# The exponential moved ahead of the transposition in a two-layer attention and expert kernel

## The diff under test

The exponential is taken before the transposition, by ScalarE, in place on the 128x256 scores, with the negated row maximum as bias. VectorE makes that negation, 128x2 in each slot, after a wait for its own row maxima. Both subtractions (ScalarE's and GpSimd's) go. After the transposition ScalarE copies the turned weights from PSUM to SBUF. Each wait follows its data: the transposition waits for the exponential and the copy of two units before, the product with the values for the copy. GpSimd waits for no slot any more.

```diff
@@ -1096,6 +1096,7 @@
         sc = [sbm(f"sc{j}", [P, BANK]) for j in range(4)]
         pt = [sbm(f"pt{j}", [P, BANK]) for j in range(2 * HG)]
         rmx = sbm("rmx", [P, 4 * QT])
+        nmx = sbm("nmx", [P, 4 * QT])
         ot = sbm("ot", [P, S])
         rz = sbm("rz", [P, QT * HG])
         at = sbm("at", [P, QT * D])
@@ -1106,8 +1107,8 @@
         yx = [sbm(f"yx{i}", [P, 2 * D]) for i in range(TPB)]
 
         S_BANK, T_BANK, G_BANKS, U_BANK, misc = bank[0:2], bank[2:4], bank[4:6], bank[6], bank[7]
-        scores, scored_max, subbed = sem("m_scores"), sem("m_scored_max"), sem("m_subtracted")
-        turned, exped = sem("m_turned"), sem("m_exp")
+        scores, row_max, scored_max, exped = sem("m_scores"), sem("m_row_max"), sem("m_scored_max"), sem("m_exp")
+        turned, p_copied = sem("m_turned"), sem("m_p_copied")
         misc_full, misc_free = sem("m_misc_full"), sem("m_misc_free")
         gu_full, tanh_done, h_done = sem("m_gu"), sem("m_tanh"), sem("m_h")
         hT_full, hT_copied, yx_full, yx_copied = sem("m_hT"), sem("m_hT_copied"), sem("m_yx"), sem("m_yx_copied")
@@ -1265,8 +1266,8 @@
 
                 def turn(n, s):
                     u = (s - LAG) % UNITS
-                    pe.wait_ge(subbed, n * UNITS + s - LAG + 1 + EARLY)
-                    pe.wait_ge(exped, n * UNITS + s - LAG - 1 + EARLY)
+                    pe.wait_ge(exped, n * UNITS + s - LAG + 1 + EARLY)
+                    pe.wait_ge(p_copied, n * UNITS + s - LAG - 1 + EARLY)
                     for i in range(QT):
                         for c in range(2):
                             mm = pe.transpose(T_BANK[u % 2][:, c * S + i * P:c * S + (i + 1) * P],
@@ -1274,7 +1275,7 @@
                     mm.then_inc(turned, 1)
 
                 def values(m, g, j):
-                    pe.wait_ge(exped, m * UNITS + (g + 1) * HG + EARLY)
+                    pe.wait_ge(p_copied, m * UNITS + (g + 1) * HG + EARLY)
                     for c in range(2):
                         for i in range(HG):
                             mm = pe.matmul(misc[i * VW:(i + 1) * VW, 0:S],
@@ -1374,19 +1375,19 @@
                     act.wait_ge(hT_full, tile(n, i) + 1)
                     act.activation(hT[:, :], g_bank(i, j)[:, :], ACT.Copy).then_inc(hT_copied, 1)
 
-                def exp(n, s):
+                def copy_p(n, s):
                     u = (s - LAG) % UNITS
                     act.wait_ge(turned, n * UNITS + s - LAG + 1 + EARLY)
-                    act.activation(pt[u % (2 * HG)][:, :], T_BANK[u % 2][:, :], ACT.Exp, scale=-1.0).then_inc(exped, 1)
-
-                def subtract(n, s):
+                    act.activation(pt[u % (2 * HG)][:, :], T_BANK[u % 2][:, :], ACT.Copy).then_inc(p_copied, 1)
+
+                def exp(n, s):
 
                     act.wait_ge(scored_max, n * UNITS + s + 1 + EARLY)
                     for i in range(QT):
                         q = (s % 4) * QT + i
                         ins = act.activation(sc[s % 4][:, i * S:(i + 1) * S], sc[s % 4][:, i * S:(i + 1) * S],
-                                             ACT.Identity, scale=-1.0, bias=rmx[:, q:q + 1])
-                    ins.then_inc(subbed, 1)
+                                             ACT.Exp, bias=nmx[:, q:q + 1])
+                    ins.then_inc(exped, 1)
 
                 def body(n, j, kind):
                     tiles = kind == MOE
@@ -1402,25 +1403,21 @@
                             elif op == "hT":
                                 hidden_T(n, i, j)
                         if s >= LAG or not first:
-                            exp(n, s)
-                        if not tiles:
-                            subtract(n, s)
+                            copy_p(n, s)
+                        exp(n, s)
                         if s == 2:
                             split_a(n + 1)
                         if s == 4:
                             split_b(n + 1)
 
-                def after_tiles():
-                    act.wait_ge(subbed, (FREE + MB) * UNITS + EARLY)
-
                 act.sem_inc(exped, EARLY)
-                act.sem_inc(subbed, EARLY)
+                act.sem_inc(p_copied, EARLY)
                 evacuate("nT", 0)
                 split_a(0)
                 split_b(0)
-                batches(act, body, lambda: None, after_tiles)
+                batches(act, body, lambda: None, lambda: None)
                 for s in range(LAG):
-                    exp(NB, s)
+                    copy_p(NB, s)
                 for op in ("pv3", "aT"):
                     evacuate(op, use(NB, op))
 
@@ -1539,7 +1536,10 @@
                             ins = dve.tensor_tensor_reduce(sc[s % 4][:, i * S:(i + 1) * S], S_BANK[s % 2][:, i * S:(i + 1) * S],
                                                            decay[:, i * S:(i + 1) * S], 1.0, -3.0e38,
                                                            ALU.mult, ALU.max, rmx[:, q:q + 1])
-                        ins.then_inc(scored_max, 1)
+                        ins.then_inc(row_max, 1)
+                        dve.wait_ge(row_max, n * UNITS + s + 1)
+                        q = (s % 4) * QT
+                        dve.tensor_scalar(nmx[:, q:q + QT], rmx[:, q:q + QT], -1.0, None, ALU.mult).then_inc(scored_max, 1)
                         if tiles:
                             for op, i in TILE_OPS.get(s - 1, []):
                                 if op == "gu":
@@ -1585,13 +1585,6 @@
                     tiles = kind == MOE
                     if tiles:
                         for s in range(UNITS):
-                            pool.wait_ge(scored_max, n * UNITS + s + 1 + EARLY)
-                            pool.sem_inc(pool_passed, 1)
-                            for i in range(QT):
-                                q = (s % 4) * QT + i
-                                ins = pool.tensor_scalar(sc[s % 4][:, i * S:(i + 1) * S], sc[s % 4][:, i * S:(i + 1) * S],
-                                                         -1.0, rmx[:, q:q + 1], ALU.mult, ALU.add)
-                            ins.then_inc(subbed, 1)
                             for op, i in TILE_OPS.get(s - 1, []):
                                 if op == "yx":
                                     next_rows(n, i)
@@ -1614,7 +1607,6 @@
                 for e in range(NE):
                     pool.indirect_dma_start(x_rows[:, :], bass.IndirectOffsetOnAxis(ap=padrow_i[:, e:e + 1], axis=0),
                                             zero_tile, None).then_inc(scattered, 16)
-                pool.wait_ge(subbed, FREE * UNITS + EARLY)
                 pool.wait_ge(scattered, (2 * NT + NE) * 16)
                 for i in range(NX):
                     load_rows(pool, i, i)
```

## The computation

```python
scores = jnp.einsum('bhsd,bhtd->bhst', q, k) / jnp.sqrt(D)
decay = jnp.exp(-jnp.abs(distance_decay[0]) * dist)
scores = scores * decay
attn = jax.nn.softmax(scores, axis=-1)
out = jnp.einsum('bhst,bhtd->bhsd', attn, v)
out = out.transpose(0, 2, 1, 3).reshape(b, s, e)
return out @ out_w.T + out_b
# experts, of each token's two:
h = g * jax.nn.sigmoid(g) * u
out = out + h @ Wdown[e].T * weights[:, e:e + 1]
```

## Where the time went without the edit

| | before |
|---|---|
| median of three runs | 2026.94 us |
| span of the profiled execution | 2026.3 us |
| PE busy | 1504.3 us (74%) |
| DVE busy | 1382.0 us (68%) |
| ACT busy | 865.4 us (43%) |
| POOL busy | 937.3 us (46%) |

### Its profile

The page is one execution under the profiler, slowest core; times in us unless marked ns, Lnnn a source line. Parts: engine busy times, 40 slices in busy tenths (PEclk is TensorE's granted clock), DMA queues, the critical chain, the costliest instruction groups (busy, mean ns, idle before and its releaser), DMA issues.

```text
span 2026.3 us, 39750 instructions
## 1 busy us (share of the span) xinstructions
PE 1504.3 (74%) x9869; PEld 1077.5 (53%) x9870; DVE 1382.0 (68%) x4563; ACT 865.4 (43%) x1865; POOL 937.3 (46%) x1421
## 2 busy tenths in 40 slices
PE   2548565656546177789999999999999999897665
PEld 1437344544345055456666666666666666665443
DVE  7879899999956455556665666666566566665665
ACT  2432322322223077844444444444444444445664
POOL 1433444454410577644444444444444444445776
PEclk9769777777865588989999999999999999999877
DMA  3000000000030234422233222332223332223544
GB/s 103 0 0 0 1 0 0 0 0 0 0 117 17 48 89 86 93 46 44 48 53 49 45 42 39 56 50 46 43 39 54 48 50 45 39 50 67 100 111 95
DMA packets 105319, 91.84 MB, mean 45 GB/s; under 512 B 13392, under 2 KB 92048, under 8 KB 104832
## 3 DMA queue, kind: packets, MB, share of 16 engines
q1 hardware_dynamic: 92192, 64.15, 18.3%
q0 software_dynamic: 13024, 26.70, 5.0%
HBM read 55.60 MB, written 35.19 MB: 45 GB/s over the span
## 4 chain that ended last, share of the span: by engine, by line
PE 36%; POOL 10%; issue 9%; DVE 8%; DMA 3%; DVEq 1%; ACT 0%; POOLq 0%; ACTq 0%
PE bank L1249 13%; POOL moe_x_rows L1612 6%; PE bank L1272 5%; PE bank L1280 5%; PE bank L1259 4%; PE bank L1311 3%; PE bank L1254 3%; DVE sc L1539 3%; DMA wum<-moe_y_rows,back 2%; DVE hh L1467 2%; POOL wgm L1636 1%; POOL wum L1636 1%; DVE qk L1434 1%; DVE rz L1496 1%; PE bank L1299 1%
## 5 line engine op out<-in xcount | busy, mean ns | idle before, releaser
L1539 DVE CUSTOM_DVE_ANT_0 sc<-bank,decay 128x256 f32<-128x256 f32 x1024 | 392.1, 421 | 390.5 <-PE bank L1311 374.5
L1592 POOL TENSOR_SCALAR sc<-sc,rmx 128x256 f32<-128x256 f32 x736 | 356.4, 494 | 484.4 <-DVE rmx L1539 482.0
L1380 ACT ACTIVATE pt<-bank 128x512 f32<-128x512 f32 x512 | 304.4, 595 | 247.3 <-PE bank L1272 232.8
L1272 PE MATMUL bank<-ident,sc 128*128 128x128 f32 x2048 | 323.8, 282 | 13.5 <-ACT sc L1387 13.5
L1272 PEld LDWEIGHTS bank<-ident,sc 128*128 128x128 f32 x2048 | 249.7, 145 | 32.1 <-ACT sc L1387 23.8
L1311 PE MATMUL bank<-kst,qst 96*128 96x256 bf16 x1024 | 204.7, 282 | 44.0 <-DMA kst<-qk_parts 37.8
L1311 PEld LDWEIGHTS bank<-kst,qst 96*128 96x128 bf16 x1024 | 99.4, 101 | 154.2 <-issue 112.5
L1371 ACT ACTIVATE hh<-bank 128x512 f32<-128x512 f32 x138 | 82.6, 599 | 221.5 <-PE bank L1249 221.5
L1280 PE MATMUL bank<-pt,va 128*32 128x256 f32 x2048 | 141.7, 395 | 39.0 <-DVE qk L1434 26.3
L1249 PE MATMUL bank<-wgm,yx 128*128 x276 | 155.7, 647 | 18.4 <-issue 8.6
L1387 ACT ACTIVATE sc<-sc,rmx 128x256 f32<-128x256 f32 x288 | 130.1, 501 | 74.9 <-DVE rmx L1539 73.6
(11 more groups left out here) (258 smaller groups left out, 2776.5 us busy)
## 6 DMA issues: line engine op xcount, KB each, us to landing
qk_parts<-qkp SPq DMA_DIRECT2D x33, 384.0 KB
qst<-qk_parts SPq DMA_DIRECT2D x198, 64.0 KB
kst<-qk_parts SPq DMA_DIRECT2D x198, 64.0 KB
xr<-moe_x_rows POOLq DMA_DIRECT2D x143, 64.0 KB, 2.1
moe_y_rows<-yx SPq DMA_DIRECT2D x138, 64.0 KB, 4.0
out_dram<-x SPq DMA_DIRECT2D x4, 896.0 KB
wgm<-in_w_gate_t_dram SPq DMA_DIRECT2D x1, 2048.0 KB, 9.4
wum<-in_w_up_t_dram SPq DMA_DIRECT2D x1, 2048.0 KB, 13.8
```

The costliest lines, as they stand in the source:

```text
L1272: mm = pe.transpose(T_BANK[u % 2][:, c * S + i * P:c * S + (i + 1) * P], sc[u % 4][:, i * S + c * P:i * S + (c + 1) * P], ident[:, :])
L1380: act.activation(pt[u % (2 * HG)][:, :], T_BANK[u % 2][:, :], ACT.Exp, scale=-1.0).then_inc(exped, 1)
L1539: ins = dve.tensor_tensor_reduce(sc[s % 4][:, i * S:(i + 1) * S], S_BANK[s % 2][:, i * S:(i + 1) * S], decay[:, i * S:(i + 1) * S], 1.0, - ...
L1592: ins = pool.tensor_scalar(sc[s % 4][:, i * S:(i + 1) * S], sc[s % 4][:, i * S:(i + 1) * S], -1.0, rmx[:, q:q + 1], ALU.mult, ALU.add)
```

## A guess before measuring

TensorE was taken to bound the stretch with tiles. Later VectorE results (14 to 20 us, a third back from slack), a few us from ScalarE's queue and 0 to 3 us elsewhere made about 13 us more: 2040 us, range 2024 to 2070.

## Measured

The edit cost 3.2% of the run time.

The changed kernel takes 2090.98 us (median of four runs, 2088.46 to 2092.39) where the kernel before takes 2027.06 us in the same sessions. The ratio is 1.0316, 95% interval 1.0301 to 1.0331: 64 us slower.

A forecast was written before the change was run, and what follows sets the result against it.

The forecast's parts named there:

- the pace of the batches with expert tiles: Stretch with expert tiles, nearly half the run: TensorE sets the pace, busy for 184.95 of 200 us.
- taking the subtraction off GpSimd: Stretch with tiles: GpSimd's subtraction, 73.7 us in 200, mostly waited for VectorE and bounded nothing.
- 0 to 3 us forecast for the two together: First five batches, beside GpSimd's scatter, and last four, waiting on gathers: together 0 to 3 us.
- the 0.1 to 0.3 us assumed: VectorE's wait and tiny negation in every slot, with gaps: 0.1 to 0.3 us, VectorE from 63% to about 70%.
- ScalarE's fuller queue "adds a few": Batches with tiles: ScalarE's fuller queue adds a few us to the run.
- 82% forecast: ScalarE in slots with tiles: from 1.26 to 2.16 us of 2.63 us, 82%, not yet the bound.
- the exponential's own reader had time: Slots with tiles: a row's weights, which the exponential makes, are wanted only two slots later.
- the price of the negation: TensorE's waits for VectorE, some three places a batch, 0.2 to 0.3 us later each: 14 to 20 us over 23 batches.
- a third of that was to come back from slack: Batches with tiles: slack of other slots should give back a third of the 14 to 20 us.
- 736 slots with tiles: Count of slots with tiles in which ScalarE gets two exponentials of 128x256 each.
- The cost per slot: ScalarE in slots with tiles: two added exponentials at 0.45 us each, 0.9 us per slot of 2.63 us.

## Review

### Why the prediction was wrong

The forecast was 2040 us, in a range of 2024 to 2070, and the kernel takes 2090.98. That it would be slower was right; the size was off by a factor of five.

**The main cause.** The change takes the exponential of the attention scores ahead of their transposition. ScalarE keeps an instruction behind the transposition, now a copy, and gets two exponentials more in every slot (one head of a batch). They stand in its list ahead of the copies that evacuate the attention output from PSUM, which TensorE needs within a slot. ScalarE works its list in order, so those evacuations wait for the exponential, and the exponential waits for VectorE. In the trace of the changed kernel TensorE newly waits 35.8 us in 21 batches for them. With the evacuations put ahead of the exponential, and the same instructions otherwise, the kernel took 2047.38 us in place of 2090.98: 44 of the 64 us were the order of one list.

**What held.** The prediction had TensorE as the pace of the batches with expert tiles, and it was the busiest engine there before and after (184.95 and 177.78 us busy of 200). It expected nothing from taking the subtraction off GpSimd, and no gain is seen: GpSimd's busy time in 200 us fell from 89.79 to 14.50, VectorE's product with the decay stayed at 421 ns, and no wait of TensorE's for GpSimd was there to vanish. The stretch up to the first tile was unchanged (870.8 and 870.4 us), and the one behind the last tile grew by 3.9 us, against 0 to 3 us forecast for the two together. VectorE's negation of the row maxima took 170 ns each in the middle of the run and put off its next work by 0.2 to 0.4 us, near the 0.1 to 0.3 us assumed. (The Trainium skill, Perfetto Trace Analysis, Optimizing Scalar/DVE Operations, gives about 60 ns of data-access overhead for VectorE on SBUF and says that the profiled latency is about twice that, an estimate of 120 ns for the access; the trace has 170 ns for the whole instruction, and it is the trace that counts.)

**The step that failed first: ScalarE's fuller queue "adds a few".** The prediction asked whether ScalarE would be full (82% forecast, 72% measured) and whether the exponential's own reader had time. Both answers were good: over 1200 to 1400 us TensorE never stood for the exponential's result. It didn't ask what stands behind the exponential in the list. At one place of the trace, ScalarE was idle for 1.38 us with a finished product to evacuate, because the exponential ahead of it waited for the negated maxima; TensorE then stood for 0.98 us. With the exponentials on ScalarE and the negation left out, the kernel took 2058.55 us, some 32 us more than before, where a few were forecast. (The Trainium skill, Perfetto Trace Analysis, Optimization Strategy, says to look at the gaps of the busiest engine and at which instruction updates the semaphore it waits on; the trace agrees, as the two new rows of TensorE's waits name the line of the evacuation.)

**The second: the price of the negation.** It was forecast at 14 to 20 us, as 0.2 to 0.3 us at each of three places a batch where TensorE waits for VectorE, and a third of that was to come back from slack. The waits came about in that size: with the negation alone put into the kernel before, two such waits are longer by 0.22 and 0.25 us a batch, and a third of 0.25 us, at a tile's hidden values, is new to the list. But the batch grew by about twice their sum, 1.37 us where nothing disturbs it (40.83 to 42.20 us), or 32 us over 23 batches; TensorE also stood some 0.4 us more a batch before the gate matmul, with no releaser in the profile, and nothing came back from slack. Yet that kernel took only 4 us more in all (2030.37 against 2026.16). In every second batch the kernel before had a stall of 2.6 us on VectorE that all three kernels with the negation lack. It is this, and no slack, that hid the cost, and the forecast had no such term.

The two costs look entangled by the run's time: 4 us for the negation alone, 32 us for the exponentials without it, 64 us for both. In the undisturbed batches they are nearly a sum: 1.37 and 2.35 us alone, 3.94 us together. The stall makes the difference, as its absence is worth more in the kernel before than in one with the exponentials moved. With the evacuations ahead the negation cost 22 us (2047.38 with, 2025.80 without), 1.47 us in an undisturbed batch. (The two runs without the negation leave out the subtraction of the row maximum and give the exponential another bias and scale; it takes 501 ns each in them too.)

**A slip.** The prediction spoke of 736 slots with tiles; there are 368, with 736 exponentials. The cost per slot was worked out with the right two, so no term hangs on it.

**Left open.** Whether the negation harms by the time it takes from VectorE or by the later arrival of its result was not separated; no kernel put it on another engine. What VectorE's stall in the kernels without the negation is, and why the negation removes it, is open as well: their instruction queue carried 83 to 85 packets in the run, that of the kernels with it 35 to 37.

### What to carry to other kernels

When work goes onto an engine with room, read its list and not its share: what stands right behind the new instruction, who needs that soon, and what the new instruction itself waits for. A copy that the busiest engine waits for belongs ahead of an instruction that waits for a third engine and isn't needed for two slots. When costs measured one at a time do not add up, compare the periods of a loop one by one before calling them entangled: here a run's time gave 4 and 32 us against 64, and the batches without a stall gave 1.37 and 2.35 us against 3.94.

### What the runs showed that was not expected

With evacuations first and no negation, ScalarE worked for 153.39 of 200 us, where it had 95.52 before the change, and the time was the same (ratio 0.9999, 0.9989 to 1.0009). That is 58 us more of work in 200 on an engine that TensorE depends on several times a slot. In the batches that no stall disturbs it cost 0.75 us each (41.58 against 40.83), less than half of what the order of the same work was worth there (1.72 us).

A small added instruction made a stall go away. The kernel before stood for 2.6 us on VectorE once in every two batches, and the added negation of 128x2 removed it together with about 50 packets of the instruction queue. So the 4 us measured for the negation hide a cost of 1.37 us in each undisturbed batch.
